# A float8 layer's chain stage: the gathered rows' weighted sum moves from VectorE to TensorE, one tile ahead, and all engines get a new order

## The chip, the cores and the metric

The kernel runs on one core of a Trainium2 chip. A core has TensorE (PE in the profile; its weight loads are PEld), VectorE (DVE), ScalarE (ACT), GpSimd (POOL) and SyncE (SP), each with a queue of its own that it works through in order; they wait for each other on semaphores. The metric is the device time of one execution in microseconds (us), 3622.73 us as the median of three runs (3622.23 to 3627.52).

## What is computed

Four layers over 4 x 512 tokens of 512 channels. Each adds to `x` the output of a feed-forward block whose input is a "mix" of `x`: a sigmoid of `x` times a ratio that depends on another input alone.

```python
out = sigmoid(x) * ratio                      # the mix; ratio from f, w, u, cond
# layer 1: 64 experts, 8 picks a token: x += sum_k weight_k * y[slot_k]
# layer 2: float8 feed-forward, both inputs quantized per token
qx, sx, sc = _reorder_quantize_x(xf, up_reorder_index)
g = _qlinear(qx, sx, sc, w_gate, ...); u = _qlinear(qx, sx, sc, w_up, ...)
t = jax.nn.silu(g) * u
qt, st, sct = _reorder_quantize_x(t, down_reorder_index)
y = _qlinear(qt, st, sct, w_down, down_reorder_index)
# layer 3: 64 experts, 8 picks, at most 64 tokens an expert
```

## The kernel before

`x` lies in SBUF with channels on partitions (`xT`). The layers run as stages with a barrier between them. The change is in one stage alone, `chain_stage` (from line 832), which ends layer 1, does all of layer 2 and begins layer 3. It goes over the 2048 tokens in 16 tiles of 128 (`TT`), and in 18 steps: step s works on three tiles at once, in three roles.

- **Tile s**: POOL has gathered the 8 expert outputs of each token (`gather`, two steps ahead, bf16, one indirect DMA a pick). DVE sums them with the routing weights (`combine`, L1153 to L1161: eight dependent operations of 512 columns, the last of which writes `total` in bf16). PE turns the sum to channels (`turn_total`), DVE adds it to `x` (`add_total`), ACT takes the sigmoid (`sigmoid_in`, into `h`), DVE multiplies by the ratio (`mix_in`), PE turns `h` to tokens (`turn_h`) and ACT copies it (`keep_h`). Then h is quantized: `range_of` finds the row maximum and its inverse (four DVE ops), ACT scales (`spread`), DVE rounds in four ops (`rounded`), PE turns `qh` (`turn_qh`) and ACT keeps it (`keep_qh`).
- **Tile s-1**: the gates in four blocks of 352 columns (`NB`, `NC`). PE multiplies both halves (`gate_up`, L992) into two PSUM buffers each. DVE scales g (`scale_g`, L1199); ACT scales u (L1074) and takes SiLU of g (L1076); POOL multiplies u by its column scale (L930) and the two together into `t` (L934). Then t, 1408 columns, is quantized like h (`range_of`, `spread`, `rounded`), turned in batches of 8 and 3 column blocks (`turn_t`, kept by `keep_qt`), and goes through the down projection (`down`, L1010, eleven matmuls of 512 columns), `scale_y`, `turn_y` and `add_y`, which writes `x_last`.
- **Tile s-2**: the last mix (`sigmoid_out`, `mix_out`), the router's logits on PE (`logits`), copies of the rows (`turn_rows`, `keep_rows`), the choice of 8 experts (`choose` and `place` on DVE, `exponents` on ACT, `places` on PE), and POOL's scatter of the rows in 8 indirect DMAs (`send`).

The order within each engine is written out by hand in a loop over the steps at the end of its block. DVE's is: the four `scale_g`, `mix_out`, `combine`, `choose`, `add_total`, range of t, `place`, rounding of t, `mix_in`, range and rounding of h, `scale_y`, `add_y`. ACT loads three function tables a step: SiLU ahead of the gates, exp ahead of the exponentials, sigmoid ahead of `sigmoid_in`. `after(engine, semaphore, n)` waits for n, or not at all where n is not positive. `LINKS`, `KEPT`, `CHOSEN` and `PLACED` are counts of a semaphore that a chain of dependent DVE operations raises by one each. The buffer `ps_tok` in PSUM takes turn_rows and turn_h; `ps_chan` takes turn_total and turn_y.

## Time and profile before

| | us |
|---|---|
| median of 3 runs | 3622.73 |
| the profiled execution, its own time | 3623.47 |
| its span, first to last instruction | 3621.9 |
| busy in the span: PE, DVE, ACT, POOL | 1973.6, 2232.1, 1127.1, 1794.3 |
| granted TensorE clock, mean over the span | 0.833 |

The span runs through all stages; the chain lies between about 2592 and 3224 us. Busy shares over the span mix stages with different limits. For this change the chain is read by itself: windows give the busy time of each engine in a stretch, and the timeline gives every instruction's start and duration with the idle time ahead of it and what ended it. Idle time of an engine costs nothing unless the next link of the chain is waiting for it. The granted clock is given as a share of 2.4 GHz: 1.00 is 2.4 GHz and 0.50 is 1.2 GHz.

### The profile page before, as it was taken

How to read it: one execution, taken by the hardware profiler on the slowest of the kernel's cores; microseconds unless marked ns; L12 is line 12 of the kernel's file. 1: busy time of each engine (PE TensorE's matmuls, PEld its weight loads, DVE VectorE, ACT ScalarE, POOL GpSimd, SP SyncE). 2: the span in 40 equal slices, each digit the busy share in tenths (PEclk: the TensorE clock that was granted, in tenths of full speed). 3: DMA queues.
4: the chain of work that ended last, by engine and by line, in shares of the span. 5: the costliest groups of instructions: out<-in, count | busy, mean ns of one | idle time of the engine just before them, and what ended most of it. 6: DMA issues, size and time to landing. Idle time of an engine off the chain costs nothing. (4 is left out here: it accounts for less than half of the span.)

```text
span 3621.9 us, 44443 instructions
## 1 busy us (share of the span) xinstructions
PE 1973.6 (54%) x8343; PEld 1064.5 (29%) x8360; DVE 2232.1 (62%) x3316; ACT 1127.1 (31%) x2164; POOL 1794.3 (50%) x1938
## 2 busy tenths in 40 slices
PE   0000004149999999971411158878444444449997
PEld 0000002025555555541201024444222223223332
DVE  5686885238888888856486535556477777721211
ACT  0002000024444454430101047777443444421111
POOL 0003452555555555547137546666667777523332
PEclk9999998569999999995655579999766666669998
DMA  8976668543434343216733256556543222029996
GB/s 210 208 171 131 146 145 281 197 177 125 146 129 145 132 158 134 82 65 192 306 116 120 96 177 205 184 173 194 150 139 102 59 57 56 21 73 255 264 265 182
DMA packets 229972, 558.50 MB, mean 154 GB/s; under 512 B 75261, under 2 KB 100478, under 8 KB 222596
## 3 DMA queue, kind: packets, MB, share of 16 engines
q1 hardware_dynamic: 144868, 317.70, 27.8%
q0 software_dynamic: 60976, 187.20, 18.1%
q10 hardware_dynamic: 24048, 52.70, 6.1%
q8 instruction: 30, 0.49, 0.1%
q14 instruction: 50, 0.41, 0.0%
HBM read 636.95 MB, written 289.52 MB: 256 GB/s over the span
## 5 line engine op out<-in xcount | busy, mean ns | idle before, releaser
L1483 PE MATMUL tiles_ps_g<-tiles_wgu,tiles_xgT 128*128 (+1 forms) x2056 | 622.0, 440 | 25.6 <-ACT tiles_xgT L1530 10.3
L1502 PE MATMUL tiles_ps_y<-tiles_wd,tiles_midT 128*128 (+2 forms) x1222 | 514.8, 539 | 0.3
L1890 POOL TENSOR_TENSOR all_hT<-all_hT 128x512 f32<-128x512 f32 x192 | 327.7, 1716 | 76.4 <-DVE all_hT L1826 68.9
L1483 PEld LDWEIGHTS tiles_ps_g<-tiles_wgu,tiles_xgT 128*128 128x128 f32 (+2 forms) x2056 | 283.5, 145 | 224.2 <-issue 103.8
L1451 POOL DMA_DIRECT2D l_y_rows<-tiles_y x289 | 164.3, 568 | 316.1 <-DVE tiles_y L1605 295.5
L751 POOL DMA_INDIRECT l_x_rows<-send_rows,send_picked x208 | 213.1, 1025 | 139.0 <-DVE send_picked L719 75.9
L1483 PE MATMUL tiles_ps_u<-tiles_wgu,tiles_xgT 128*128 x776 | 266.6, 487 | 0.0
L1546 ACT ACTIVATE tiles_sil<-tiles_ps_g 128x384 f32<-128x384 f32 (+1 forms) x161 | 68.2, 424 | 489.0 <-PE tiles_ps_u L1483 313.7
L1436 POOL DMA_INDIRECT out_rows<-tiles_y,tiles_ids x64 | 91.2, 1425 | 259.3 <-DMA out_rows<-tiles_y,tiles_ids 228.6
L1502 PEld LDWEIGHTS tiles_ps_y<-tiles_wd,tiles_midT 128*128 128x128 f32 (+2 forms) x1222 | 170.6, 151 | 160.7 <-issue 132.1
L518 PE MATMUL route_ps_lgT<-all_hT,route_gw 128*16 (+3 forms) x64 | 36.8, 728 | 320.0 <-DMA route_gw<-in_l_router 320.0
L1591 DVE TENSOR_SCALAR tiles_den<-tiles_sil 128x192 bf16<-128x192 bf16 x192 | 87.2, 454 | 176.2 <-ACT tiles_sil L1544 176.2
L940 POOL DMA_INDIRECT l_x_rows<-chain_rows,chain_picks x128 | 149.2, 1165 | 78.6 <-issue 48.7
L1483 PEld LDWEIGHTS tiles_ps_u<-tiles_wgu,tiles_xgT 128*128 128x128 f32 x776 | 148.1, 191 | 103.1 <-issue 0.9
L1419 POOL TENSOR_TENSOR tiles_sil<-tiles_den,tiles_gu 128x192 bf16<-128x192 bf16 x192 | 104.0, 542 | 137.7 <-ACT tiles_den L1552 137.6
L1530 ACT ACTIVATE tiles_xgT<-tiles_ps_x 128x512 f32<-128x512 f32 (+1 forms) x161 | 82.4, 512 | 283.1 <-PE tiles_ps_x L1471 283.0
L1810 DVE RECIPROCAL all_hT<-all_hT 128x512 f32<-128x512 f32 x48 | 160.9, 3353 | 7.4 <-DVE all_hT L1808 5.9
L1826 DVE TENSOR_TENSOR_SCAN all_hT<-all_hT,all_decay 128x511 f32<-128x511 f32 x96 | 164.1, 1709 | 0.0
L1594 DVE TENSOR_TENSOR tiles_mid<-tiles_sil,tiles_ps_g 64x192 f32<-64x192 f32 x64 | 22.1, 346 | 220.6 <-ACT tiles_sil L1546 220.6
L112 PE MATMUL factors_tf_ps<-factors_condT,all_ones 128*128 128x4 f32 x2 | 0.6, 366 | 282.8 <-DMA factors_condT<-in_cond 282.8
L191 POOL DMA_DIRECT2D l_gate_up_bf<-in_l_gate_up x16 | 9.0, 561 | 286.4 <-PEq L38 286.4
L1558 ACT ACTIVATE tiles_midT<-tiles_ps_m 96x256 bf16<-96x256 bf16 (+2 forms) x353 | 133.9, 379 | 12.2 <-PE tiles_ps_m L1492 12.0
(309 smaller groups left out, 4799.8 us busy)
## 6 DMA issues: line engine op xcount, KB each, us to landing
tiles_wgu<-l_gate_up SPq DMA_DIRECT2D x97, 1536.0 KB
tiles_wd<-l_down SPq DMA_DIRECT2D x97, 768.0 KB
tiles_wgu<-l_gate_up_bf SPq DMA_DIRECT2D x192, 384.0 KB
l_x_rows<-route_zeros SPq DMA_DIRECT2D x24, 2048.0 KB, 29.8
tiles_wgu<-in_l_gate_up SPq DMA_DIRECT2D x64, 768.0 KB
tiles_wd<-l_down_bf SPq DMA_DIRECT2D x192, 192.0 KB
l_gate_up<-unpack_gate_up_out ACTq DMA_DIRECT2D x68, 384.0 KB
tiles_xg<-l_x_rows SPq DMA_DIRECT2D x97, 256.0 KB, 2.7
```

What stands on the lines that cost most here:

```text
L751: pool.indirect_dma_start(x_rows, off, rows[j][:, :], None).then_inc(sent[j], 16)
L940: pool.indirect_dma_start(x_rows, bass.IndirectOffsetOnAxis(ap=picks[i % 3][:, k:k + 1], axis=0), rows[i % 3][:, :], None, bounds_check=r_ ...
L1419: pool.tensor_tensor(sil[t.j][:, :], den[t.j][:, :], gu[t.j][:, 0:inner], ALU.mult).then_inc(gated, 1)
L1436: pool.indirect_dma_start(sums, bass.IndirectOffsetOnAxis(ap=ids[d.j][:, :], axis=0), y[d.j][:, :], None, compute_op=ALU.add).then_inc(sum ...
L1451: pool.dma_start(y_rows[bass.ds(d.n * T, T), :], y[d.j][:, :]).then_inc(y_out[d.j], 16)
L1483: last = pe.matmul(ps[b][:, 0:hi - lo], xgT[t.j][:, kt, :], home(wgu, at, kt)[:, lo:hi], start=kt == 0, stop=kt == CT - 1)
L1502: last = pe.matmul(ps_y[t.j % 2][:, :], midT[t.j][:, c, :], home(wd, at, c), start=c == 0, stop=c == IC - 1)
L1558: act.activation(midT[t.j][:, :, :], ps_m[:, :, :], ACT.Copy).then_inc(m_kept, 1)
L1591: dve.tensor_scalar(den[t.j][:, :], sil[t.j][:, :], 1.0, None, ALU.add).then_inc(chain, 1)
L1810: dve.reciprocal(self.df, self.df).then_inc(self.finish, 1)
L1826: dve.tensor_tensor_scan(bwd[:, SEQ - 2::-1], data[:, SEQ - 1:0:-1], rate.broadcast_to([P, SEQ - 1]), 0.0, ALU.add, ALU.mult).then_inc(sel ...
L1890: add = lambda a, b: pool.tensor_tensor(a, a, b, ALU.add).then_inc(self.sums, 1)
```

## The change

The weighted sum of tile i becomes 24 matmuls on PE that accumulate in `ps_tok`. The stationary operand of each is a unit matrix scaled row by row with a token's weight, the moving one is the gathered rows of one pick (512 columns, bf16). So that no precision is lost, each fp32 weight is split into three bf16 parts once at the start (`split_weights`, eight small DVE operations), which gives 3 parts x 8 picks. ACT makes the 24 scaled unit matrices of a tile (`scale_idents`, copies of 128 columns with a per-partition scale), two tiles ahead of the step, in five portions of 4, 4, 2, 8 and 6; ACT also copies the finished sum to bf16 (`keep_total`). The sum of tile s+1 is made in step s.

In the gates, ACT no longer scales u and POOL no longer multiplies it: POOL multiplies SiLU(g) by u's column scale, and DVE multiplies that with u's PSUM buffer and the row scale (`gated`). All four engines' orders are new. `turn_total` stands first on PE, ahead of the gates; block 2 of the gates also waits for the copy of tile s-2's logits, and the sigmoid table is loaded ahead of `sigmoid_out`, not `sigmoid_in`.

```diff
 @block.gpsimd
     def middle(i):
-        after(pool, t_round, LINKS * i)
         for b in range(NB):
-            n = NB * i + b
-            pool.wait_ge(u_scaled, n + 1)
-            pool.tensor_tensor(u[:, b, :], u[:, b, :], row_scale[...], ALU.mult).then_inc(u_whole, 1)
-            pool.wait_ge(u_whole, n + 1)
-            pool.wait_ge(sil_done, n + 1)
-            pool.tensor_tensor(t[...], sil[:, b, :], u[:, b, :], ALU.mult).then_inc(t_done, 1)
+            pool.wait_ge(sil_done, NB * i + b + 1)
+            pool.tensor_tensor(sil[:, b, :], sil[:, b, :], row_scale[...], ALU.mult).then_inc(sil_scaled, 1)
 @block.tensor
     def turn_total(i):
-        pe.wait_ge(combined, K * (i + 1))
+        pe.wait_ge(total_kept, i + 1)
         after(pe, y_added, i - 1)
...
+    def combine(i):
+        pe.wait_ge(got_in[i % 3], 16 * K * (i // 3 + 1))
+        pe.wait_ge(idents_done, PARTS * K * (i + 1))
+        after(pe, row_kept, i - 2)
+        after(pe, h_kept, i)
+        for k in range(K):
+            for part_of in range(PARTS):
+                last = pe.matmul(ps_tok[:, :], scaled_ident[i % 2][:, part_of, k, :], got[i % 3][:, k, :],
+                                 start=k == 0 and part_of == 0, stop=k == K - 1 and part_of == PARTS - 1)
+        last.then_inc(combined, 1)
-    def gate_up(i):
+    def gate_up(i, b):
         pe.wait_ge(qh_kept, i + 1)
-        for b in range(NB):
-            after(pe, g_scaled, NB * i + b - 1)
-            after(pe, u_scaled, NB * i + b - 1)
+        after(pe, t_done, NB * i + b - 1)
+        if b == 2:
+            after(pe, route_step, PLACED * (i - 1) + KEPT)
...
     for step in range(TT + 2):
-        gate_up(step - 1); logits, turn_rows(step - 2); turn_total(step); places(step - 2)
-        turn_t(step - 1, 0); turn_h(step); turn_t(step - 1, 1); down(step - 1); turn_qh(step); turn_y(step - 1)
+        turn_total(step); gate_up(step - 1, 0), (.., 1); logits, turn_rows(step - 2); gate_up(step - 1, 2), (.., 3)
+        turn_h(step); places(step - 2); combine(step + 1)
+        turn_t(step - 1, 0), (.., 1); down(step - 1); turn_qh(step); turn_y(step - 1)
 @block.scalar
+    def scale_idents(i, share=ALL):
+        after(act, combined, i - 1)
+        for n in range(*share):
+            k, part_of = n // PARTS, n % PARTS
+            act.activation(scaled_ident[i % 2][:, part_of, k, :], ident_bf[:, :], ACT.Copy,
+                           scale=part[:, part_of, i * K + k:i * K + k + 1]).then_inc(idents_done, 1)
+    def keep_total(i):
+        act.wait_ge(combined, i + 1)
+        after(act, total_turned, i - 1)
+        act.activation(total[i % 2][:, :], ps_tok[:, :], ACT.Copy).then_inc(total_kept, 1)
-        act.activation(u[:, b, :], ps_u[b % 2][:, :], ACT.Copy, scale=hscale[i % 2][:, :]).then_inc(u_scaled, 1)
     for step in range(TT + 2):
-        gate; keep_rows, exponents; sigmoid_in; spread t; keep_qt 0; keep_h; keep_qt 1; spread h; keep_qh; sigmoid_out
+        sigmoid_in; idents 0:4; gate 0, 1; idents 4:8; keep_rows; gate 2, 3; keep_h; exponents; idents 8:10
+        spread t; idents 10:18; keep_total(step + 1); keep_qt 0, 1; spread h; keep_qh; idents 18:24; sigmoid_out
 @block.vector
-    def combine(i): ...
+    def gated(i, b):
+        dve.wait_ge(sil_scaled, NB * i + b + 1)
+        dve.scalar_tensor_tensor(t[:, b * NC:(b + 1) * NC], ps_u[b % 2][:, :], hscale[i % 2][:, :], sil[:, b, :],
+                                 ALU.mult, ALU.mult).then_inc(t_done, 1)
     for step in range(TT + 2):
-        scale_g 0..3; mix_out; combine; choose; add_total; range t; place; rounded t; mix_in; range, rounded h; scale_y; add_y
+        add_total; scale_g 0, 1; mix_out; gated 0; choose; scale_g 2; gated 1; scale_g 3; gated 2; mix_in; gated 3
+        range t; place; rounded t; range, rounded h; scale_y; add_y
```

The lines of the four loops are written here as a list of what is called; in the code each call stands under a test that its tile exists.

## Rows read from the trace of the kernel before

**Rows 1.** Windows: steps 2-15, one, step 16: length, busy (instructions), clock, DMA.

```profile
2659.41:3173.45 514.04, 235.01 (x1248) 147.91 (x1260) 388.31 (x714) 213.86 (x308) 365.49 (x320) 0.66 0.22 61
...
2842.88:2879.93 37.05, 17.76 (x91) 11.33 (x90) 27.74 (x52) 15.31 (x22) 27.47 (x24) 0.63 0.30 74
...
3173.45:3204.26 30.81, 14.72 (x73) 8.65 (x71) 15.57 (x33) 12.87 (x18) 17.22 (x16) 0.67 0.04 12
```

**Rows 2.** Timeline, step from 2842.88: start, duration, engine, line, operands, [idle before <-releaser].

```profile
2842.91 0.63 ACT L1102 ACTIVATE chain_hn<-chain_x_last 128x512 f32<-128x512 f32 x1 [1.41 <-DVE chain_x_last L1210]
...
2843.56 1.28 ACT L1070 ACT_TABLE_LOAD   x1
...
2844.86 0.55 ACT L1074 ACTIVATE chain_u<-chain_ps_u,chain_hscale 128x352 f32<-128x352 f32 x1
...
2845.31 0.49 ACT L1076 ACTIVATE chain_sil<-chain_g 128x352 f32<-128x352 f32 x1
...
2845.52 0.43 PEld L992 LDWEIGHTS chain_ps_g<-float_qwT,chain_qhT 128*128 128x128 bf16 x4 [1.34 <-DVE chain_g L1199]
...
2845.56 0.93 POOL L930 TENSOR_TENSOR chain_u<-chain_u,float_row_scale 128x352 f32<-128x352 f32 x1 [4.22 <-ACT chain_u L1074]
...
2846.95 0.58 DVE L1199 SCALAR_TENSOR_TENSOR chain_g<-chain_ps_g,chain_hscale,float_row_scale 128x352 f32<-128x352 f32 x1 [1.78 <-PE chain_ps_u L992]
```

**Rows 3.** Timeline, DVE from mix_out to qt, and ACT's spread_t.

```profile
2848.64 1.29 DVE L1176 TENSOR_TENSOR chain_hn<-chain_hn,all_hT 128x512 f32<-128x512 f32 x1
...
2858.20 0.22 DVE L1216 COPY chain_lg<-chain_ps_g 128x64 f32<-128x64 f32 x1
...
2859.84 1.61 DVE L1180 TENSOR_REDUCE chain_tmax<-chain_t 128x1 f32<-128x1408 f32 x1
...
2861.95 0.23 DVE L1227 TENSOR_TENSOR chain_wt<-chain_ex,chain_sel 128x64 f32<-128x64 f32 x1
...
2862.06 1.47 ACT L1111 ACTIVATE chain_spread_t<-chain_t,chain_tinv 128x1408 f32<-128x1408 f32 x1 [0.41 <-DVE chain_tinv L1183]
...
2864.27 0.89 DVE L1189 TENSOR_SCALAR chain_spread_t<-chain_spread_t 128x1408 int32<-128x1408 int32 x1
...
2867.84 1.62 DVE L1193 TENSOR_TENSOR chain_qt<-chain_moved_t,chain_spread_t 128x1408 bf16<-128x1408 f32 x1
...
2869.38 0.68 DVE L1171 TENSOR_TENSOR chain_h<-chain_h,all_hT 128x512 f32<-128x512 f32 x1
```

**Rows 4.** Timeline, the tail of the step behind qt.

```profile
2870.24 0.76 PEld L974 LDWEIGHTS chain_ps_tok<-all_ident,chain_h 128*128 128x128 f32 x4
...
2871.51 0.59 ACT L1107 ACTIVATE chain_hs<-chain_ps_tok 128x512 f32<-128x512 f32 x1
...
2872.81 0.13 PEld L1010 LDWEIGHTS chain_ps_y<-float_qdT,chain_qtT 128*128 128x128 bf16 x2 [0.85 <-ACT chain_qtT L1122]
...
2877.73 0.75 DVE L1205 SCALAR_TENSOR_TENSOR chain_y<-chain_ps_y,chain_tscale,float_out_scale 128x512 f32<-128x512 f32 x1 [1.14 <-PE chain_ps_y L1010]
...
2878.04 0.60 ACT L1116 ACTIVATE chain_qhT<-chain_ps_turn 128x512 bf16<-128x512 bf16 x1 [3.89 <-PE chain_ps_turn L982]
...
2879.24 0.69 DVE L1210 TENSOR_TENSOR chain_x_last<-all_xT,chain_ps_chan 128x512 f32<-128x512 f32 x1 [0.76 <-PE chain_ps_chan L1017]
```

**Rows 5.** Windows around two blocks of gates and the projection; clock ahead of DMA.

```profile
2843.00:2850.00 7.00, 4.10 (x28) 2.29 (x25) 3.61 (x6) 5.70 (x10) 4.28 (x5) 1.00 0.01 4
...
2852.00:2876.00 24.00, 8.15 (x36) 5.07 (x37) 20.13 (x43) 8.93 (x11) 19.50 (x17) 0.50 0.44 111
...
2877.40:2880.60 3.20, 2.67 (x20) 1.88 (x19) 1.60 (x3) 1.23 (x2) 0.67 (x1) 0.95 0.02 0
```

**Rows 6.** Timeline, start of the stage, tile 0.

```profile
2607.54 0.49 DVE L1158 TENSOR_SCALAR chain_acc<-all_hT,float_weight_of 128x512 f32<-128x512 bf16 x1 [14.46 <-DMA all_hT<-l_y_rows,float_slot_of]
...
2623.52 0.60 ACT L1116 ACTIVATE chain_qhT<-chain_ps_turn 128x512 bf16<-128x512 bf16 x1 [3.21 <-PE chain_ps_turn L982]
...
2626.74 0.58 DVE L1199 SCALAR_TENSOR_TENSOR chain_g<-chain_ps_g,chain_hscale,float_row_scale 128x352 f32<-128x352 f32 x1 [3.92 <-PE chain_ps_u L992]
```

More of the change, by code:

```diff
@@ L1044, in _ @@
             pe.wait_ge(gw_in, 16)
+            combine(0)
             for step in range(TT + 2):
+                if real(step):
+                    turn_total(step)
                 if real(step - 1):
-                    gate_up(step - 1)
+                    gate_up(step - 1, 0)
+                    gate_up(step - 1, 1)
                 if real(step - 2):
@@ L1050, in _ @@
                     turn_rows(step - 2)
+                if real(step - 1):
+                    gate_up(step - 1, 2)
+                    gate_up(step - 1, 3)
                 if real(step):
-                    turn_total(step)
+                    turn_h(step)
                 if real(step - 2):
                     places(step - 2)
+                if real(step + 1):
+                    combine(step + 1)
                 if real(step - 1):
                     turn_t(step - 1, 0)
-                if real(step):
-                    turn_h(step)
-                if real(step - 1):
                     turn_t(step - 1, 1)
@@ L1151, in linked, with split_weights @@
                 return link
-            def combine(i):
-                got_i, w = got[i % 3], weight_of[:, i, :]
-                dve.wait_ge(got_in[i % 3], 16 * K * (i // 3 + 1))
-                after(dve, total_turned, i - 1)
-                link = linked(combined, K * i)
-                link(1, dve.tensor_scalar(acc[:, :], got_i[:, 0, :], w[:, 0:1], None, ALU.mult))
-                for k in range(1, K):
-                    dst = total[i % 2] if k == K - 1 else acc
-                    link(k + 1, dve.scalar_tensor_tensor(dst[:, :], got_i[:, k, :], w[:, k:k + 1], acc[:, :], ALU.mult, ALU.add))
+            def split_weights():
+                link = linked(parts, 0)
+                flat = weight_of[:, :, :].rearrange("p t k -> p (t k)")
+                link(1, dve.tensor_copy(part_bf[:, :], flat))
+                link(2, dve.tensor_copy(part[:, 0, :], part_bf[:, :]))
+                link(3, dve.tensor_tensor(rest[:, :], flat, part[:, 0, :], ALU.subtract))
+                link(4, dve.tensor_copy(part_bf[:, :], rest[:, :]))
+                link(5, dve.tensor_copy(part[:, 1, :], part_bf[:, :]))
+                link(6, dve.tensor_tensor(rest[:, :], rest[:, :], part[:, 1, :], ALU.subtract))
+                link(7, dve.tensor_copy(part_bf[:, :], rest[:, :]))
+                dve.tensor_copy(part[:, 2, :], part_bf[:, :]).then_inc(parts, 1)
             def add_total(i):
@@ L1247, in _ @@
             for step in range(TT + 2):
-                if real(step - 1):
-                    scale_g(step - 1)
-                if real(step - 2):
-                    mix_out(step - 2)
-                if real(step):
-                    combine(step)
-                if real(step - 2):
-                    choose(step - 2)
                 if real(step):
@@ L1258, in _ @@
                 if real(step - 1):
+                    scale_g(step - 1, 0)
+                    scale_g(step - 1, 1)
+                if real(step - 2):
+                    mix_out(step - 2)
+                if real(step - 1):
+                    gated(step - 1, 0)
+                if real(step - 2):
+                    choose(step - 2)
+                if real(step - 1):
+                    scale_g(step - 1, 2)
+                    gated(step - 1, 1)
+                    scale_g(step - 1, 3)
+                    gated(step - 1, 2)
+                if real(step):
+                    mix_in(step)
+                if real(step - 1):
                     i = step - 1
+                    gated(i, 3)
                     dve.wait_ge(t_done, NB * (i + 1))
@@ L1267, in _ @@
                 if real(step):
-                    mix_in(step)
                     dve.wait_ge(h_kept, step + 1)
```

103 lines of the change are left out of this document (64 added, 39 removed).

## The prediction

> **What bounds the kernel now.** I read the windows first. The stage that changes, the chain, holds one step per tile, and fourteen full steps take 514.04 us, 36.72 us each, of a span of 3621.9 us [rows 1]. In one such step of 37.05 us the fullest engine is DVE with 27.74 us, then POOL with 27.47; TensorE has 17.76 and ACT 15.31 [rows 1]. No engine is full, so the length of a step is a chain of waits, and I followed it in the timeline. I count from the end of add_y of tile s-2, at 2842.88, just before ACT starts on it [rows 2]. The weighted sum of tile s sits on DVE between the end of mix_out (2848.64 + 1.29) and the copy of the logits (2858.20): 8.27 us [rows 3]. It delays the range of t, which starts 16.96 us into the step (2859.84). Range, place and rounded follow without a gap, and qt is ready at 2867.84 + 1.62 = 2869.46, at 26.58 [rows 3]. From there to the end of the next add_y (2879.24 + 0.69 = 2879.93) is the tail of 10.47 us, set by PE and ACT: turning qt, keeping it, the down projection from 2872.81 to the start of scale_y at 2877.73 (4.92 us at half clock), scale_y, turn, add [rows 4]. So before: 26.58 + 10.47 = 37.05.
>
> **Part 1: the sum leaves DVE.** It frees 8.27 us, and four products (gated) come in, which have one operand in PSUM like scale_g and are priced as it, 0.58 us [rows 2]: 2.3 us. DVE's work falls by 6 us a step, to some 22. That would be the gain if DVE were the bound. It is no longer; what counts is when the range of t can start.
>
> **Part 2: the new way to it.** All times from the same zero, each op by its row.
> ACT: keep_qh ended 1.29 us before zero (2878.04 + 0.60 against 2879.93) [rows 4]. Now six unit matrices come first. No row has a 128-column copy in a row of such copies. The scaled 352-column copy and the next ACT op start 0.45 us apart; between 352 and 1408 columns the durations rise from 0.55 to 1.47, 0.87 ns a column [rows 2, 3]. If all of the 0.45 scaled with columns, 128 would cost 0.16; if nothing did, 0.45; by the slope it is 0.45 less 224 x 0.87 ns, 0.25, with the PSUM read in it. I take 0.21, nearer the low end since these read SBUF and none waits. Six: 1.26, to -0.03. Then the sigmoid table, 1.28 [rows 2] (1.25), sigmoid_out 0.63 (1.88), sigmoid_in 0.63 (2.51), four matrices 0.84 (3.35), SiLU table 1.28 and a gap (4.65), first SiLU 0.49 (5.14) [rows 2]. POOL starts 0.15 after ACT's end and takes 0.93 [rows 2]: 6.22. gated(0) 0.62: 6.84. The copy of the logits 0.26: 7.10.
> PE: block 2 waits for gated(0) and for that copy. From the first weight load of a block to the DVE op that reads it is 1.43 us at full clock (2845.52 to 2846.95) [rows 2]: scale_g(2) at 8.6. DVE then does gated(1), and only that releases block 3: 0.58 + 0.58 + 0.10 + 1.43, so scale_g(3) at 11.3. Work that this covers, and its latest end: turn_total and add_total 1.3; scale_g(1) 3.7, since blocks 0 and 1 now stand behind turn_total and so behind zero, where before they began a microsecond ahead of it; mix_out 4.4; logits and turn_rows 6.2. Without that cover the last would cost what it lacks to 7.1.
> Clock: PE has idle gaps on both sides of blocks 2 and 3. The clock was full from 2843 to 2850 and half from 2852 to 2876 [rows 5]. The first block of the stage, at half clock, needed 2.62 us from keep_qh's end (2623.52 + 0.60) to 2626.74 [rows 6], less 0.05 to its load 1.14 more than the 1.43. I put 0.4 on it, one step in three with one slow block; the ends are 0 and 2.3. So scale_g(3) at 11.7.
> DVE: gated(2), mix_in, gated(3). mix_in runs beside POOL's last product, so 1.29 like mix_out and not 0.68 like mix_in alone [rows 3]; gated(3) ends 3.3 after scale_g(3) starts, and the range starts at **15.0 instead of 16.96**.
>
> **Part 3: from the range to qt.** The range takes 2.11 to the first op of place (2859.84 to 2861.95) [rows 3]. New is a wait: place needs the exponentials, and ACT now loads the exp table only behind keep_h, which stands behind mix_in and turn_h. mix_in ends 2.54 after scale_g(3) starts; turn_h's load to keep_h is 1.27 (2870.24 to 2871.51), keep_h 0.59 [rows 4], table 1.30, exponential 0.35 (64 columns; by the slope from 0.55 it would be 0.30), so place starts at 6.15 instead of 3.3 + 2.11 = 5.41: 0.74 lost. Queued behind it on DVE are rounded and all that follows. ACT's two matrices and spread_t (1.47) [rows 3] end at 8.0, before place does. place 2.32 (2861.95 to 2864.27), rounded 5.19 to the end of qt [rows 3]. qt at 15.0 + 2.11 + 0.74 + 2.32 + 5.19 = 25.36, against 26.58: **1.2 us a step gained**.
>
> **Part 4: the tail.** The 24 matmuls of combine(s+1) start behind places and keep_h, at about 16.6. At half clock they take 24 x 0.43 = 10.3 us (the projection's eleven, as wide, take 4.92 with some 0.2 to the reader), at full clock half of it, 5.2. The clock rose some 4.6 us after the down projection began (2872.81 to the window from 2877.40, at 0.95) [rows 4, 5], so ten run slow and the rest fast: 7.2 us, to 23.8, and keep_total ends at 24.4. Both are hidden, with 1 us to spare, behind DVE's rounding; at half clock throughout they would stick out by 1.5 us. Then PE is nearly idle for 4 us (it turns qt, 0.5 us of work), and before the clock went from full to half within 2 us of such a gap (between 2850 and 2852) [rows 5], so I take the down projection as slow as before, 4.92. mix_in and turn_h leave the tail, which gains nothing: the projection, not qh, ends last there. spread_h now stands behind keep_qt(1), qh ends near 6.5 after qt, before the projection's 8.3. Tail 10.47. POOL: without four products, its queue of 8 gathers and 8 sends ends about 1 us into the next step and is first needed at 5.3.
>
> **Part 5: the ends.** Start: the first sum was begun on DVE at 2607.54 [rows 6]. On PE it takes 7.2 + 0.6 instead of DVE's 6 (eight ops of 0.75, as scale_y of the same width [rows 4]). Then combine(1) and keep_total(1) stand ahead of tile 0's spread_h: before the first turn_qh I reckon from 2620, 7.8 + 0.6, then spread_h, rounding and turning (estimates by width from spread_t's 1.47 and rounded's 5.19: 0.7, 2.4, 0.6), so keep_qh(0) at 2632 where it was 2623.52 [rows 6]. Step 1 has neither logits nor exponentials to wait for and gives back 2.5. Net +6. The weights' split and 48 matrices (some 12 us) lie under the gather of tile 0. End: step 16 has no sum in either kernel and takes 30.81 [rows 1]; the new ping-pong of the gates costs it 1.7. Steps 14 and 15 make fewer matrices: -1.
>
> **Sum.** 14 x -1.2 = -16.8; +6 +1.7 -1 = **-10.1 us**. The profiled execution took 3623.47 (span 3621.9 and 1.6 around it), 0.7 over the median of 3622.73; so 3613.4 by it and 3612.7 by the median. I forecast **3613**.
>
> **A rule of the skill on part 2.** The 0.45 us between the starts of two ACT ops, 352 columns wide, is what the row shows [rows 2]. The Trainium skill, "ScalarE: Activation LUTs", Rules for kernel authors, says to budget about 0.3 us per ACTIVATE plus 0.83 ns per element, which for 352 is 0.59 and does not agree with the 0.45; for 128 columns it is an estimate of 0.41, and with ten matrices on the way the sum would be 28 us higher.
>
> **Rivals.**
> A (forecast, chance 0.40): the waits give back most of DVE's time, 3606 to 3620.
> B, the clock stays up through the idle stretch before the down projection (0.15): the projection takes 2.8 instead of 4.92, 2.1 a step, 3613 - 29 = 3584. For it: combine keeps PE at work just before. Against: the gap of 4 us.
> C, unit matrices cost more: ten stand on ACT between keep_qh and the first SiLU. At 0.28 to 0.31 each, 0.7 to 1.0 a step, 3623 to 3627 (0.15). If ACT doesn't overlap them at all, each takes its duration, 0.55 less 224 columns at 0.87 ns, 0.36, up to the 0.45 of part 2: 1.5 to 2.4 a step, 3634 to 3647 (0.08). The Trainium skill's budget above falls between these two.
> D, slower than before (0.12): PE falls to half clock before the logits. It was at full clock in blocks and fell in the idle stretch behind them [rows 5]; now there are four such stretches, at 2.9, 6.2, 8.4 and 11. Logits and turn_rows then end at 7.7, blocks 2 and 3 cost 1.14 more each: +2.7 a step over A, 3651. It decides from 0.72 a step over A: one slow block in every step is enough to lose the gain. The Trainium skill, "TensorE: Matmul & The Clock Gate", Part 1, calls the half rate the default that only activity lifts; by that rule more idle stretches mean more slow blocks, as in D, and the trace's half clock from 2852 to 2876 agrees.
> E, DVE's six microseconds all show (0.04): 3623 - 84 + 7 = 3546. Against: the waits above.
> F, the change doesn't do what it says, since combine(s+1) stands waiting for its gathers and blocks PE (0.02): 3650. Against: they are issued a whole step ahead.
> The other 0.04 is spread around.
>
> **Numbers.** Range 3584 to 3641: it holds A, B down to its price and C but for its top. A measurement of this kernel can tell about 0.2%, 7.2 us, so faster means under 3615.5, slower over 3630. Faster: 0.65 of A, B and E, 0.46. Same: the rest of A, most of C, 0.30. Slower: D, F, C without overlap and what is left, 0.24.
>
> **What would show it.** A full step near 35.5 us from one add_y to the next; the range of t at about 15 after it; DVE waiting for PE ahead of scale_g(2) and (3) and for POOL ahead of gated(0); a wait of place for the exponentials; matrices 0.21 apart; combine over in some 7 us, with its clock rising within it; the down projection still about 4.9. Wrong if DVE shows no such waits, if the granted clock is half in blocks 2 and 3 or full in the projection, or if the matrices are 0.3 or more apart.

## The result, and the profile after

The changed kernel takes **3602.07 us** (median of 11 runs, 3596.62 to 3613.85 but for one of 3768.24; its neighbours 3622.23, 3614.18 to 3627.66): a ratio of 0.995, 95% interval 0.9935 to 0.9966. The run of 3768.24 was in a slower state of the chip, at a granted clock of 0.78 where the others had 0.85 to 0.86, and the ratio leaves it out. The forecast was 3613, range 3584 to 3641. So the kernel is faster by half a percent, clear of the noise: by 20 us where 10 were foreseen. The profiled execution took 3597.36 (span 3595.8), at the fast end of its runs.

Windows of the kernel after: steps 2 to 15, one step, step 16 (columns as in [rows 1]), then of the same step: block 2 of the gates (first line), the stretch of the sum (two lines), qt's turning and the start of the projection (two lines).

```profile
2665.19:3146.97 481.78, 303.33 (x1578) 161.49 (x1579) 300.57 (x658) 274.91 (x556) 294.14 (x264) 0.84 0.23 65
2873.09:2907.93 34.84, 22.49 (x114) 11.61 (x114) 21.42 (x47) 20.66 (x44) 22.26 (x20) 0.85 0.16 47
3146.97:3178.18 31.21, 13.48 (x74) 7.53 (x71) 16.60 (x38) 10.77 (x14) 13.32 (x12) 0.73 0.04 11
...
2882.00:2884.00 2.00, 0.74 (x6) 0.31 (x4) 1.07 (x2) 0.50 (x1) 0.41 (x1) 1.00 0.36 135
...
2890.00:2892.00 2.00, 2.00 (x6) 0.70 (x5) 1.79 (x11) 1.92 (x3) 1.46 (x2) 0.50 0.30 82
2892.00:2894.00 2.00, 2.00 (x11) 0.87 (x10) 1.90 (x6) 2.00 (x8) 1.70 (x2) 0.97 0.40 123
...
2898.00:2900.00 2.00, 0.79 (x11) 0.63 (x11) 0.95 (x4) 1.02 (x1) 1.67 (x2) 0.74 0.32 102
2900.00:2902.00 2.00, 1.42 (x6) 0.43 (x4) 0.55 (x2) 1.10 (x2) 1.42 (x2) 0.50 0.33 99
```

Against [rows 1] DVE's work in steps 2 to 15 fell by 388.31 - 300.57 = 87.7 us (6.3 a step), and the fourteen steps by 514.04 - 481.78 = 32.3. Set beside the forecast's own terms it reads so. Each step runs from one add_y to the next, and the start from the first gather to the first add_y, which ends step 1:

| | before | after | difference | forecast |
|---|---|---|---|---|
| stage start to zero of step 2 | 66.43 | 74.67 | +8.2 | +6 |
| steps 2 to 13, mean of one | 36.69 | 34.67 | -2.02 | -1.2 |
| the twelve together | | | -24.2 | -14.4 |
| steps 14 and 15 together | | | -8.0 | -3.4 |
| step 16 | 30.81 | 31.21 | +0.4 | +1.7 |
| sum | | | -23.6 | -10.1 |

The spans differ by 26.1: the 23.6, and 2.5 by which the stage itself began earlier, in stages that the change doesn't touch.

Timeline of the kernel after in the step from 2873.09 (columns as in [rows 2]), up to the exponentials and place.

```profile
2871.32 0.60 ACT L1142 ACTIVATE chain_qhT<-chain_ps_turn 128x512 bf16<-128x512 bf16 x1 [4.79 <-PE chain_ps_turn L993]
...
2871.82 1.85 ACT L1091 ACTIVATE chain_scaled_ident<-all_ident_bf,chain_part 128x128 bf16<-128x128 bf16 x6
...
2876.03 1.26 ACT L1091 ACTIVATE chain_scaled_ident<-all_ident_bf,chain_part 128x128 bf16<-128x128 bf16 x4
...
2878.61 0.88 ACT L1104 ACTIVATE chain_sil<-chain_g 128x352 f32<-128x352 f32 x2
...
2879.19 1.80 POOL L932 TENSOR_TENSOR chain_sil<-chain_sil,float_row_scale 128x352 f32<-128x352 f32 x2 [3.59 <-ACT chain_sil L1104]
...
2880.14 0.58 DVE L1254 SCALAR_TENSOR_TENSOR chain_t<-chain_ps_u,chain_hscale,chain_sil 128x352 f32<-128x352 f32 x1 [2.92 <-POOL chain_sil L932]
...
2881.01 0.76 PE L1003 MATMUL chain_ps_g<-float_qwT,chain_qhT 128*128 128x352 bf16 x4 [1.74 <-DVE chain_lg L1271]
...
2882.40 0.58 DVE L1249 SCALAR_TENSOR_TENSOR chain_g<-chain_ps_g,chain_hscale,float_row_scale 128x352 f32<-128x352 f32 x1 [0.63 <-PE chain_ps_u L1003]
...
2885.01 0.58 DVE L1249 SCALAR_TENSOR_TENSOR chain_g<-chain_ps_g,chain_hscale,float_row_scale 128x352 f32<-128x352 f32 x1 [1.54 <-PE chain_ps_u L1003]
...
2886.00 0.68 DVE L1222 TENSOR_TENSOR chain_h<-chain_h,all_hT 128x512 f32<-128x512 f32 x1
2886.20 1.27 POOL L932 TENSOR_TENSOR chain_sil<-chain_sil,float_row_scale 128x352 f32<-128x352 f32 x1 [1.68 <-ACT chain_sil L1104]
...
2887.51 0.58 DVE L1254 SCALAR_TENSOR_TENSOR chain_t<-chain_ps_u,chain_hscale,chain_sil 128x352 f32<-128x352 f32 x1 [0.82 <-POOL chain_sil L932]
...
2888.12 1.62 DVE L1231 TENSOR_REDUCE chain_tmax<-chain_t 128x1 f32<-128x1408 f32 x1
...
2888.18 7.03 PE L975 MATMUL chain_ps_tok<-all_hT,chain_scaled_ident 128*128 128x512 bf16 x24 [0.39 <-ACT chain_hs L1133]
...
2889.34 0.35 ACT L1117 ACTIVATE chain_ex<-chain_lg,chain_top 128x64 f32<-128x64 f32 x1
...
2890.24 0.25 DVE L1282 TENSOR_TENSOR chain_wt<-chain_ex,chain_sel 128x64 f32<-128x64 f32 x1
```

And its tail, which answers to [rows 4]. After it come the 48 matrices at the start of the stage, and the group of the later ones (duration in ns: least, median, most).

```profile
2896.26 1.62 DVE L1244 TENSOR_TENSOR chain_qt<-chain_moved_t,chain_spread_t 128x1408 bf16<-128x1408 f32 x1
...
2900.83 4.88 PE L1021 MATMUL chain_ps_y<-float_qdT,chain_qtT 128*128 128x512 bf16 x11 [0.58 <-ACT chain_qtT L1148]
...
2905.74 0.75 DVE L1260 SCALAR_TENSOR_TENSOR chain_y<-chain_ps_y,chain_tscale,float_out_scale 128x512 f32<-128x512 f32 x1 [1.93 <-PE chain_ps_y L1021]
...
2907.24 0.69 DVE L1265 TENSOR_TENSOR chain_x_last<-all_xT,chain_ps_chan 128x512 f32<-128x512 f32 x1 [0.75 <-PE chain_ps_chan L1028]
```

```profile
2592.08 14.11 ACT L1091 ACTIVATE chain_scaled_ident<-all_ident_bf,chain_part 128x128 bf16<-128x128 bf16 x48 [0.97 <-DVE chain_part L1212]
```

```profile
L1091 ACT ACTIVATE chain_scaled_ident<-all_ident_bf,chain_part x358: 384/386/393, 2599.7 to 3081.4; 128x128 bf16<-128x128 bf16 x179
```

Read with zero at 2873.09: ten matrices stand before the first SiLU; that SiLU starts at 5.5, POOL at 6.1, and DVE, which has waited 2.92 us, multiplies block 0 at 7.05. The copy of the logits stands right behind that on DVE, and with it PE begins block 2 at 7.9. scale_g(2) comes at 9.3, scale_g(3) at 11.9, the range of t at 15.0, qt ends at 24.8 and the step at 34.84, 10.05 after it. The sum, 7.03 us, ends at 22.1 and nobody waits for it.

### The profile page after: what moved, and what is told of

The parts are those of the page before. It is cut to its first block and busy times, and to the rows that moved or that the text cites. A ratio compares the mean times of both kernels' runs of the same rounds, so it can differ in the third digit from the quotient of the medians.

```text
span 3595.8 us, 45421 instructions
## 1 busy us (share of the span) xinstructions
PE 2062.7 (57%) x8743; PEld 1080.7 (30%) x8744; DVE 2138.6 (59%) x3260; ACT 1210.0 (34%) x2500; POOL 1714.5 (48%) x1874
## 5 line engine op out<-in xcount | busy, mean ns | idle before, releaser
L939 POOL DMA_INDIRECT l_x_rows<-chain_rows,chain_picks x128 | 132.7, 1036 | 69.0 <-issue 37.8
L1622 ACT ACTIVATE tiles_midT<-tiles_ps_m 96x256 bf16<-96x256 bf16 (+2 forms) x353 | 134.1, 380 | 11.9 <-PE tiles_ps_m L1556 11.8
```

The costliest lines, as they stand in the source:

```text
L939: pool.indirect_dma_start(x_rows, bass.IndirectOffsetOnAxis(ap=picks[i % 3][:, k:k + 1], axis=0), rows[i % 3][:, :], None, bounds_check=r_ ...
L1622: act.activation(midT[t.j][:, :, :], ps_m[:, :, :], ACT.Copy).then_inc(m_kept, 1)
```

## Experiments

In each, the neighbouring runs of the kernel before had a median of 3621.4 to 3623.9. Times inside a step are counted from the end of the add_y ahead of it. What follows step 16, which no edit touches, took 412 to 421 us in the profiled executions (417.6 in the kernel after), so the steps carry the argument, and a few us of the whole time need not come from them.

**What DVE's sum was worth.** The kernel before with one of the sum's eight operations left; seven of eight picked rows are left out.

```diff
-                for k in range(1, K):
-                    dst = total[i % 2] if k == K - 1 else acc
-                    link(k + 1, dve.scalar_tensor_tensor(dst[:, :], ...
+                dve.tensor_scalar(total[i % 2][:, :], got_i[:, 0, :], w[:, 0:1], None, ALU.mult).then_inc(combined, 1)
```

> Edit: the kernel before, with its old order, but the weighted sum on DVE cut from eight operations to one (only the first pick counts, so this part of the result is left out). It prices the sum in the old order. Theory W: the sum of 8.3 us was nearly all on the path there, the range of t starts as soon as POOL has finished t (10.8 us into a step, as in step 16), so a step falls from 36.7 to about 31 us and the kernel to about 3540, far below the new kernel's 3602: the new kernel gives most of that back in its own waits. Rival D: other work bounds both kernels, the step falls by about 2 us as in the new kernel, 3595.

Measured: 3528.02 (ratio 0.9745, 0.9719 to 0.977). Steps 2 to 13 take 30.69 in the mean, 6.0 less than before. The range of t starts at 10.8 in every second step and at 11.6 in the others, against 16.95. Timeline, DVE, in the step from 2831.97, where it waits for POOL:

```profile
2842.75 1.62 DVE L1176 TENSOR_REDUCE chain_tmax<-chain_t 128x1 f32<-128x1408 f32 x1 [0.36 <-POOL chain_t L934]
```

So in the old order nearly all of the sum lay on the path: of the 8.27 us one operation, 1.0, is left, and 6.0 show; the rest goes into waits. 6.0 us a step were to be had, the real change keeps 2.0, and the new order gives 4.0 back. The other experiments look for these four.

**What the sum costs on PE.** One matmul in place of 24.

```diff
-                for k in range(K):
-                    for part_of in range(PARTS):
-                        last = pe.matmul(ps_tok[:, :], scaled_ident[i % 2][:, part_of, k, :], got[i % 3][:, k, :], ...
+                last = pe.matmul(ps_tok[:, :], scaled_ident[i % 2][:, 0, 0, :], got[i % 3][:, 0, :], start=True, stop=True)
```

> The new kernel with one matmul in the place of the 24 of each weighted sum; seven of eight picked rows are left out of the computation. Matrices and gathers stay. Theory (the sum is hidden on PE from the second tile on, and only the first one lies on the path of the stage's start): 3602 less 7 for the first sum = 3595, or 3601 if without the 24 matmuls TensorE's clock is at half when qt is turned (0.4 us a step). Rival (part of the sum of each tile shows): 3580 or less. Rival (the 24 matmuls keep the clock up for what follows and for the gate blocks of the next step): 3610 or more, with more blocks at half clock.

Measured: 3596.28 (0.9923, 0.9902 to 0.9943). The start of the stage is 5.04 shorter (69.63 against 74.67), and steps 2 to 13 are the same (34.75 in the mean against 34.67; in both kernels two of the twelve have block 3 at half clock). So from the second step on the sum is free. It hardly sets the clock of what follows either: the mean over steps 2 to 15 fell from 0.84 to 0.75 (window below), and the projection takes the same 4.1 to 4.9 us in both. Only qt's turning is touched: from the end of qt to the projection's first weights it is 3.35 in all twelve steps here, and 2.9 to 3.2 in six of the twelve with the whole sum.

```profile
2665.00:3150.00 485.00, 227.21 (x1285) 131.92 (x1286) 302.50 (x660) 274.84 (x559) 294.02 (x264) 0.75 0.23 65
```

**What the matrices cost.** None made in the loop.

```diff
-                after(act, combined, i - 1)
+                if i >= 2:
+                    return
...
-                pe.wait_ge(idents_done, PARTS * K * (i + 1))
+                pe.wait_ge(idents_done, PARTS * K * min(i + 1, 2))
```

> The new kernel, but only the unit matrices of tiles 0 and 1 are made; all later tiles are summed with those, so their rows carry the weights of tiles 0 and 1 and the outputs are wrong in value, not in amount of work. Takes 22 x 14 scaled copies off ACT, ten of them ahead of the first SiLU of each step. Theory (ten matrices at 0.29 us stand on ACT between keep_qh and the first SiLU, 2.9 us, and the steps without them, 14 and 15, were for that reason 1.4 to 2 us shorter than the rest): scale_g(2) falls from 9.2 to about 7.4 us into the step, where the copy of the logits holds it, the full step from 34.7 to about 32.5, the whole from 3602 to about 3570. Rival (the gates' new ping-pong between DVE, ACT and POOL sets the step and the matrices fill ACT's waits): 3595 to 3602, scale_g(2) stays at 9.

Measured: 3563.95 (0.9836, 0.9816 to 0.9857). scale_g(2) at 7.41 in every step, the range at 13.14, steps 31.8 to 33.3. The theory held, in place and size (32.49 in the mean, about 32.5 expected). It also explains steps 14 and 15 of the real kernel, where fewer or no matrices stand before the SiLU (scale_g(2) at 8.14 and 7.41), and 2.6 us of the start (72.09 against 74.67): steps 0 and 1 make the matrices of tiles 2 and 3 beside tile 0's own ACT work.

**The same matrices, elsewhere.** All are made, but none between keep_qh and the first SiLU: they fill ACT's waits behind keep_rows, between gates 2 and 3, ahead of keep_h, and around spread_t.

```diff
-    SHARES = tuple(zip((0, 4, 8, 10, 18), (4, 8, 10, 18, PARTS * K)))
+    SHARES = tuple(zip((0, 5, 11, 14, 16), (5, 11, 14, 16, PARTS * K)))
...
                 if real(step - 2):
                     keep_rows(step - 2)
+                if real(ahead):
+                    scale_idents(ahead, SHARES[0])
                 if real(step - 1):
                     gate(step - 1, 2)
+                if real(ahead):
+                    scale_idents(ahead, SHARES[1])
...
```

> Edit: in the new kernel the ten unit matrices that ACT makes between keep_qh and the first SiLU (six at the end of a step, four at its start) are made at other places where ACT is idle: behind keep_rows 5, between SiLU 2 and 3 6, ahead of keep_h 3, ahead of spread_t 2, behind it 8. Work unchanged. Theory W (a step is a chain of waits that begins on ACT): ten matrices at 0.29 us leave the way, the DVE op scale_g of block 2 starts at about 7.4 us of the step instead of 9.1 to 9.3, as it does in the new kernel's step 15, which makes none; a step falls by 1.7 to 1.9 us, the kernel by 20 to 25 us against the new one, to about 3579. Rival D (DVE or POOL work bounds the new step): no change, 3602.

Measured: **3565.89** (0.9853, 0.9831 to 0.9875), as without matrices at all. One step (columns as in [rows 1]) and the range of t in the step from 2860.67:

```profile
2860.67:2893.61 32.94, 22.02 (x113) 11.56 (x114) 21.42 (x48) 20.68 (x43) 23.08 (x21) 0.84 0.17 49
```

```profile
2873.81 1.62 DVE L1232 TENSOR_REDUCE chain_tmax<-chain_t 128x1 f32<-128x1408 f32 x1
```

ACT does the same 20.7 us of work; only its order is different. That is 2.25 us a step (steps 2 to 13, 32.42 in the mean). The range of t comes 1.9 earlier in the mean: 1.7 in most steps, and the two blocks at half clock are gone. The other 0.3 lies in the tail: qt is turned at full clock in eleven of the twelve steps, and the projection takes 4.9 in one step and 3.8 to 4.0 in the next, 4.43 in the mean against 4.50. The whole is 13 us under what was expected. The steps account for some 5 of it, and as much again, 5.6 us in the profiled executions, fell behind step 16, where this edit changes nothing.

**The clock of the projection.** Sixteen more matmuls, whose result nobody reads, where PE is nearly idle ahead of the projection.

```diff
+                    busy(step - 1, 10)
                     turn_t(step - 1, 0)
+                    busy(step - 1, 4)
                     turn_t(step - 1, 1)
+                    busy(step - 1, 2)
                     down(step - 1)
```

> Edit: in the new kernel PE gets 16 further matmuls of 512 columns a step into the projection's PSUM buffer, which the projection then overwrites: 10 ahead of the first turning of qt, 4 ahead of the second, 2 ahead of the down projection. They fall where PE is idle. Nothing of the result changes. Theory K (the projection is slow because PE's clock falls to half in the idle stretch between combine and it): granted clock 1.00 through the projection, which takes 2.8 us instead of 4.9; then qh is what ends last, so a step falls by about 1.8 us and the kernel to about 3576. Rival: the extra matmuls only push the turning of qt back, or the clock stays at half: 3602 or more.

Measured: 3584.74 (0.9895, 0.9869 to 0.9921), a gain of 17 us over the change itself. Windows of the step from 2901.15: all of it, blocks 2 and 3 of the gates, the projection.

```profile
2901.15:2936.14 34.99, 26.05 (x128) 13.67 (x130) 21.33 (x48) 20.45 (x44) 22.65 (x21) 0.80 0.31 77
2909.00:2916.00 7.00, 4.78 (x16) 2.03 (x16) 2.65 (x10) 1.42 (x4) 1.13 (x2) 0.54 0.10 39
2928.50:2934.50 6.00, 4.79 (x31) 2.09 (x29) 3.50 (x9) 2.12 (x3) 4.51 (x5) 1.00 0.29 94
```

The projection now runs at 1.00, and scale_y follows 2.9 us after its first weights in steps 2 to 13. But gates ran at half clock in ten of these twelve steps, where they did in two without the extra work. In six (3, 6, 7, 9, 12 and 13) it is in blocks 2 and 3, and costs: scale_g(3) comes at 13.2 to 14.1 instead of 12.1. In the other four (2, 4, 8 and 10) it is in blocks 0 and 1 and costs nothing, since block 2 waits for more than them: scale_g(1) at 4.63 instead of 2.95, scale_g(2) at 9.46 as in steps 5 and 11, which have no slow block. The first 4 us of step 4:

```profile
2734.66:2738.66 4.00, 3.86 (x18) 2.17 (x19) 1.27 (x2) 3.97 (x10) 3.08 (x4) 0.59 0.56 219
```

Both edits together, the moved matrices and the sixteen matmuls:

> Edit: both of the edits before (unit matrices at idle places of ACT, extra matmuls that keep PE busy ahead of the projection). Theories W and K: they touch different stretches of a step and add up, about -3.6 us a step, 3550. If they share a bound (POOL's gathers and sends, 22 us a step, or DVE), less than the sum of the two.

Measured: 3572.01 (0.9861, 0.9838 to 0.9885), not 3550. It is 6 us slower than the moved matrices alone. Steps 2 to 13 take 33.04 in the mean: six of them 34.3 to 34.4, four 31.6 to 31.7. In the six, blocks 0 and 1 run at half clock again (0.57 over the first 4 us), the logits come late, and scale_g(2) is at 10.9 to 11.1. Windows of one of 34.4: all of it, the blocks 0 and 1 with the logits, blocks 2 and 3, the projection.

```profile
2894.03:2928.43 34.40, 26.29 (x128) 13.95 (x130) 21.61 (x47) 21.00 (x44) 22.35 (x21) 0.85 0.31 78
2895.00:2900.00 5.00, 3.62 (x15) 1.77 (x13) 2.34 (x4) 2.90 (x4) 4.05 (x5) 0.73 0.03 0
2903.00:2908.00 5.00, 3.37 (x17) 1.54 (x14) 1.40 (x3) 4.30 (x13) 0.93 (x1) 0.85 0.14 54
2921.00:2927.00 6.00, 4.58 (x28) 1.87 (x25) 3.57 (x9) 2.30 (x4) 4.47 (x6) 1.00 0.28 90
```

A shorter step had a second price. POOL's queue of 16 indirect DMAs does not shrink with it, and its last send stands ahead of the first product of the gates. Timeline of POOL in one of the good steps, zero at 2928.43:

```profile
2932.03 1.39 POOL L939 DMA_INDIRECT l_x_rows<-chain_rows,chain_picks  x1 [0.30 <-issue]
2933.44 1.83 POOL L932 TENSOR_TENSOR chain_sil<-chain_sil,float_row_scale 128x352 f32<-128x352 f32 x2
```

In these steps the first product waits until 5.0 for it (3.8 with the moved matrices alone), and scale_g(2) comes at 8.25 and not at 7.41. So the two gains don't add: the clock lost in blocks 0 and 1 is the larger part of the loss, and POOL's place in the gates the smaller.

**The gates as before, in the new order.** ACT scales u, POOL does both products, PE's next block waits only for g and u to be scaled.

```diff
-                after(pe, t_done, NB * i + b - 1)
+                after(pe, g_scaled, NB * i + b - 1)
+                after(pe, u_scaled, NB * i + b - 1)
...
+                act.activation(spread_t[:, b * NC:(b + 1) * NC], ps_u[b % 2][:, :], ACT.Copy, scale=hscale[i % 2][:, :]).then_inc(u_scaled, 1)
...
+                    pool.tensor_tensor(t[:, b * NC:(b + 1) * NC], sil[:, b, :], spread_t[:, b * NC:(b + 1) * NC], ALU.mult).then_inc(t_done, 1)
```

> The new kernel with the gates' products as before: u scaled by ACT out of PSUM, both products on POOL, none on DVE, and a gate block released once g and u of the block two before are scaled. The new order of the engines and the matrices stay. Theory (of the 6.0 us that DVE's sum was worth a step, most is given back in blocks 2 and 3 waiting for gated(0) and gated(1)): scale_g(2) no longer waits for POOL but for the copy of the logits alone, about 7.2 us into the step, scale_g(3) at about 8.9, the range of t at about 12.5 instead of 14.9, the whole about 3570. Rival (POOL's eight products and ACT's four more copies are as late as DVE's own products): range of t at 14.5 or later, 3597 or more.

Measured: 3589.58 (0.9909, 0.9887 to 0.9931). scale_g(2) at 7.5 and scale_g(3) at 8.7, both as the theory said; but the range of t at 14.1, between the 12.5 of the theory and the 14.5 of its rival. POOL's first, one longer, and last product in the step from 2867.28, and DVE's range:

```profile
2873.30 0.93 POOL L934 TENSOR_TENSOR chain_spread_t<-chain_spread_t,float_row_scale 128x352 f32<-128x352 f32 x1 [3.85 <-ACT chain_spread_t L1111]
...
2877.10 1.38 POOL L934 TENSOR_TENSOR chain_spread_t<-chain_spread_t,float_row_scale 128x352 f32<-128x352 f32 x1
...
2880.45 0.93 POOL L938 TENSOR_TENSOR chain_t<-chain_sil,chain_spread_t 128x352 f32<-128x352 f32 x1
```

```profile
2881.41 1.62 DVE L1240 TENSOR_REDUCE chain_tmax<-chain_t 128x1 f32<-128x1408 f32 x1 [3.73 <-POOL chain_t L938]
```

Eight products in a row from 6.0 to 14.1: the blocks' waits are gone, and POOL has become the bound, with a start at 6.0 that the ten matrices ahead of it on ACT still set: in step 15, which has none, the range comes at 12.35. Each kernel was right about one half: the change shortened POOL's part and put POOL into PE's chain; this one frees PE and overloads POOL.

**POOL out of the gates.** On top of the moved matrices: DVE scales g and u of a block one behind the other and multiplies by SiLU later; all four blocks run ahead of the logits. This edit is more than one move: turn_h and keep_h go behind the sum, and the matrices are made in portions of 5, 2, 12 and 5, so the 2.5 us that it gains belong to all of it together.

```diff
-                after(pe, t_done, NB * i + b - 1)
-                if b == 2:
-                    after(pe, route_step, PLACED * (i - 1) + KEPT)
+                after(pe, u_scaled, NB * i + b - 1)
...
+            def scale_u(i, b):
+                dve.scalar_tensor_tensor(t[:, b * NC:(b + 1) * NC], ps_u[b % 2][:, :], hscale[i % 2][:, :],
+                                         row_scale[:, F8_INNER + b * NC:F8_INNER + (b + 1) * NC], ALU.mult, ALU.mult).then_inc(u_scaled, 1)
...
             def gated(i, b):
-                dve.wait_ge(sil_scaled, NB * i + b + 1)
...
+                dve.tensor_tensor(t[:, b * NC:(b + 1) * NC], t[:, b * NC:(b + 1) * NC], sil[:, b, :], ALU.mult).then_inc(t_done, 1)
```

> From the kernel of the moved matrices (3565.89): POOL leaves the gates; DVE scales g and u of a block one behind the other out of PSUM, with the row scale in the same op, and multiplies by SiLU later; all four gate blocks run ahead of the logits, PE then takes logits, rows, places, the sum of the next tile and turn_h. DVE does 2.3 us a step more, but no block waits for ACT or POOL. Theory (the waits between engines in blocks 2 and 3 are what is left of the old sum's 6 us): last block scaled at about 7, range of t at about 11, qt at about 21.5 instead of 22.9, full step about 31, the whole about 3548. Rival (DVE's own work is by now the bound and the added 2.3 us all show): 3590 or more.

Measured: **3534.20** (0.9758, 0.9736 to 0.9779), 14 better than the theory. Steps 2 to 13 take 29.91 in the mean. DVE in the step from 2843.26, from the last scale_g to the range of t, and the window of the step:

```profile
2848.83 0.58 DVE L1231 SCALAR_TENSOR_TENSOR chain_g<-chain_ps_g,chain_hscale,float_row_scale 128x352 f32<-128x352 f32 x1
2849.33 0.57 DVE L1235 SCALAR_TENSOR_TENSOR chain_t<-chain_ps_u,chain_hscale,float_row_scale 128x352 f32<-128x352 f32 x1
2849.82 0.68 DVE L1204 TENSOR_TENSOR chain_h<-chain_h,all_hT 128x512 f32<-128x512 f32 x1
2850.42 1.83 DVE L1241 TENSOR_TENSOR chain_t<-chain_t,chain_sil 128x352 f32<-128x352 f32 x4
...
2853.20 1.61 DVE L1213 TENSOR_REDUCE chain_tmax<-chain_t 128x1 f32<-128x1408 f32 x1
```

```profile
2843.26:2873.53 30.27, 22.24 (x114) 11.60 (x114) 22.71 (x52) 20.46 (x44) 17.31 (x17) 0.83 0.18 54
```

DVE does 22.71 us instead of 21.42, and the range of t starts at 9.9 instead of 13.1 or 15.0: the engine with more work is ready sooner, since the blocks wait for nobody but it. A step is now shorter with the sum in than in the kernel before without it (30.69); over the whole the two are level (3534.20 against 3528.02, with intervals that overlap).

**Two last moves**, each on top of POOL out of the gates. First the busy matmuls again, now that no block waits for ACT or POOL.

```diff
+                    busy(step - 1, 8)
                     turn_t(step - 1, 0)
+                    busy(step - 1, 2)
                     turn_t(step - 1, 1)
+                    busy(step - 1, 2)
```

> The kernel in which POOL is out of the gates (3534.20), with 12 more matmuls of TensorE in each step (8 ahead of the first turning of qt, 2 ahead of the second, 2 ahead of the down projection), whose result nobody reads: they only keep TensorE at work in the stretch where the clock fell before. Theory (the clock falls in the nearly idle stretch between the sum and the projection, and the gate blocks, which now follow on each other without a wait, keep theirs): projection 2.9 instead of 4.9 us, 15 x 2.0 less, 3504. Rival (work added in one stretch is paid back in another, as when it was added to the new kernel and gate blocks fell to half clock): 3525 to 3545.

Measured: 3515.81 (0.971, 0.9673 to 0.9746), between the theory's 3504 and the rival's 3525. The projection takes 2.9 to 3.3 us; but in steps 5, 7, 9, 11 and 13 the blocks 0 and 1 run at half clock. Windows of such a step: all, its first 4 us, the projection.

```profile
2866.16:2895.49 29.33, 21.80 (x124) 12.13 (x126) 22.54 (x52) 20.67 (x44) 16.53 (x16) 0.94 0.38 91
2866.16:2870.16 4.00, 3.85 (x18) 2.30 (x19) 1.57 (x4) 3.09 (x5) 3.08 (x4) 0.57 0.35 103
2890.00:2895.00 5.00, 3.63 (x20) 1.64 (x19) 3.16 (x6) 2.05 (x4) 3.93 (x4) 1.00 0.04 4
```

Then, without them, turn_total behind the first gate block, and the last five matrices behind spread_h.

```diff
                 if real(step - 1):
-                    for b in range(NB):
-                        gate_up(step - 1, b)
+                    gate_up(step - 1, 0)
+                if real(step):
+                    turn_total(step)
...
                     spread(step, h_round, hs, spread_h, hinv20, h_spread)
+                if real(ahead):
+                    scale_idents(ahead, SHARES[3])
```

> The kernel in which POOL is out of the gates (3534.20), with two moves: turn_total stands behind the first gate block instead of ahead of it (add_total behind scale_g(0) and scale_u(0)), and the last five unit matrices stand behind spread_h, where ACT idles 4.8 us, instead of ahead of keep_qt. Theory (both stand on the path: scale_g(0) comes at 0.5 instead of 1.76 as in step 16, which has no total, and keep_qt(0) 0.7 earlier): step 30.0 to about 28.3, the whole about 3508. Rival (sigmoid_in and the SiLU table then come 1 us later and hold back the products with SiLU; keep_qt is not what the projection waits for): 3525 or more.

Measured: **3506.39** (0.9686, 0.9664 to 0.9708). scale_g(0) at 0.5, the range at 9.1, steps 2 to 13 at 28.46 in the mean. It is the fastest version tried, 96 us under the change.

## Why the forecast was right, and where it was not

It named the side and the mechanism: the sum's time would be given back in waits that the new order brings. The waits of the gates are where it put them (DVE ahead of scale_g(2), of scale_g(3) and, 2.92 us, of gated(0)), the range of t starts at 14.8 to 15.0 in ten of the twelve steps (forecast 15.0), the combine takes 7.03 us with a clock that rises within it (7.2), the projection 4.88 at half clock in the step shown (4.92). That the waits are the cause is shown by the kernels in which the matrices or POOL were taken out of them: 2.25 and another 2.5 us a step (34.67, 32.42, 29.91), more than the 4.0 that the order had given back. But the gain was twice the forecast one, the likeliest value 11 us too high, and several steps were off. Over the twelve steps the gain of 2.0 is 1.8 in qt (24.8 against 26.6; forecast 1.2) and 0.25 in the tail (forecast 0). The terms that made the difference are the 0.74 of part 3 and, in the last steps, the matrices of part 5.

**Part 2, a unit matrix at 0.21.** It is 14.11 / 48 = 0.29: the lower price of rival C. The step chose the end of "nothing waits, they read SBUF" over the slope's 0.25, and both are too low. Of an operation of 0.386 us only 0.09 overlaps with the next. Ten of them come to 2.9 us, not 2.1. In scale_g(2) that shows: 9.1 to 9.3 where 8.6 was forecast. The Trainium skill, "ScalarE: Activation LUTs", What ACT_TABLE_LOAD costs, gives for an ACTIVATE with a pointer operand 280 ns + 0.833 ns an element, with 93 ns of overlap: an estimate of 0.29 for 128 columns, and the trace agrees; the 0.41 that the prediction worked out from the same page's rules for kernel authors leaves out the overlap and is not what the rows show.

**Part 2, mix_in at 1.29.** It took 0.68. It began 0.20 us ahead of POOL's product, and the product took 1.27 instead of 0.93. In the kernel before POOL was already running when mix_out began, and mix_out took the 1.29 [rows 3]. Which of the two pays is decided by who starts first. Of this 0.6 little is left: gated(3) then waits 0.82 for the longer product, and the way from scale_g(3) to the range is 3.1 instead of 3.3. In the step shown the matrices cost 0.7 more than forecast; that 0.2, 0.1 in the ping-pong and the 0.4 set aside for the clock paid for it. That the range of t came out at 15.0 is luck in this part: misses of both signs cancel.

**Part 2, a block at half clock in one step of three.** It was two of twelve, steps 7 and 13 (35.7 us each), and there it cost the 1.1 of the forecast. Slow blocks, the price in rival D, exist and are rare in this kernel. By the rule that the prediction cites for D (the Trainium skill, "TensorE: Matmul & The Clock Gate", Part 1: half rate is the default state and activity lifts it) more idle stretches mean more slow blocks; here four such stretches a step brought one in two of the twelve.

**Part 3, place waits 0.74 for the exponentials.** There is no such wait: the exponentials end at 2889.69 and place begins at 2890.24. Against scale_g(3) mix_in ended 1.67 later and not 2.54, and turn_h, at full clock, took 0.69 to keep_h and not 1.27, so the exponentials were ready at 4.7 and not at 6.15. From the range to the end of qt it is 9.76 us, not 10.36. The matrices were as far off, but no other miss offset this one, so it is where most of the unforeseen gain of a step comes from.

**Part 4, tail 10.47.** It was 10.05 in the step shown and 9.6 to 9.9 in most. Here qt was turned at full clock (2.9 us from its end to the projection's first weights, before it was 3.35); in the others the projection itself is shorter, 4.1 to 4.7 us, since the clock rises within it. The forecast took 4.92 for all of them, and a tail of 10.47 for the kernel before as well, whose own projections were already 3.8 to 4.9 and its tails 10.11 in the mean. So against it the tail gained only 0.25 (9.86). The sum ahead is not the reason for the shorter projections, as the kernel with one matmul shows.

In the step shown qt ends 0.57 and the tail 0.42 under the forecast; over the twelve, the two with a block at half clock among them, the gain is 2.0 instead of 1.2.

**Part 5.** Start +8.2 for +6: the two sums show with 5.0 where the kernel before had DVE's, and the matrices of tiles 2 and 3, which this part did not count, with 2.6. Steps 14 and 15 gain 4.0 each, not 1.7: the part took off too little for the missing matrices. Of the ten ahead of the first SiLU step 14 has six and step 15 none, and scale_g(2) comes at 8.14 and 7.41 instead of 9.1. Step 16 loses 0.4, not 1.7.

**The rivals.** B (clock up through the projection, 2.8 us) did not happen; it took added matmuls to bring it about, and they were paid for in the gates. C's lower price came true, and its time did not, since other terms of the step fell the other way. Of D, a block at half clock came in two steps, behind the logits and not ahead of them. E is refuted by the 4 us given back, F by the sum that ends 2.7 us before qt.

## What to carry to other kernels

Before work is moved to an idle engine, ask in which wait of that engine it will stand: here ten small operations of 24 cost 2.25 us a step in front of a function that others wait for, and nothing measurable in ACT's other waits. Count the engines in the loop that lets a buffer be used again; a chain PE, DVE, ACT, POOL, DVE for a PSUM buffer cost more than doing one more product a block on the busiest of them, 1.3 us a step on DVE. Take away the work itself first, as a bound: the kernel before with one of the sum's eight operations names the prize, 6.0 us a step, and shows the 2.0 as a third of it.

## What the runs showed of the hardware

- A full clock bought in one stretch is partly paid back in another. With extra matmuls ahead of the projection, steps with a gate block at half clock went from 2 in 12 to 10 (3584.74), and with POOL out of the gates blocks 0 and 1 alternate, 0.57 granted in every second step and 1.00 between, though the program does the same in each. Of 15 x 2.0 us hoped for, 18.4 were left. What sets the alternation stays open: no run separates it.
- A DVE product of two SBUF operands and a POOL product slow down only whichever starts second: 0.68 against 1.29 on DVE, 0.93 against 1.27 or 1.38 on POOL. The Trainium skill, "SBUF — State Buffer", SBUF: two separate sides, states that the one that starts first holds the shared ports for the whole instruction; the trace agrees within 0.15 us: mix_out began with 0.75 of POOL's product still to run, and its own 0.68 became 1.29. scale_g and gated, with one operand in PSUM, took 0.57 to 0.58 wherever they stood, beside POOL or not.
- The 16 indirect DMAs of a step occupy POOL for 1.3 us each, three of the gathers for 1.7 to 2.4, together 23 us. After the change the last send ends 2.5 to 2.9 us into the next step, in a step of 31.6 us it ends at 5.0, and from there it holds back whatever POOL does next.
